# Bias tables read from repeated lines pair by pair, statistics per batch, and a reordered seam between attention and experts

### Which function is being tuned?

```python
# x: (8, 512, 128); 16 heads of 64; 8 experts with hidden size 352, top 2
sa, ca, ga, sb, cb, gb = split(silu(c) @ wmod)             # per batch; |ga|, |gb| at least 0.25, sign kept
h = layernorm(x) * (1 + ca) + sa
bias = rel_bias[buckets(k - q)]                            # depends on k - q only; constant beyond 91
attn = softmax((h @ Wq)(h @ Wk)^T / 4 + bias)
x = x + ga * (attn @ (h @ Wv)) @ Wo
h = layernorm(x) * (1 + cb) + sb
top2 = top_k(h @ Wg.T, 2)                                  # for each of 4096 tokens
x = x + gb * sum_over_top2(score * W3[e] @ (silu(W1[e] @ h) * (W2[e] @ h)))
```

### What was edited?

Start: each head's line is stored 23 times in DRAM, and partition p of a table reads from a copy and offset that give the order wanted, so that no matmul turns it. Tables are loaded per pair of heads on SyncE's queue, the later ones between the placements of the first slots; the row maxima of a pair wait for its tables. The far halves of the bias come from one matmul over all four key tiles. Statistics are made for batch 0 first and for each next batch inside the slots, sharing the instructions of the router's root. Gates are widened by four matmuls inside slot 0. A part of the inputs is loaded from ScalarE's queue.

Seam: the scatter of batch 6 begins inside the last slot, and three loads of rows go ahead of the block's end where it was eight. In the expert stage the residual, the statistics and the root of batch 7 are spread over tiles 1 to 8 and the root is made on VectorE alone (a start from the bits, four refinements); the routing follows seven tiles later than it did, in smaller steps. Of the outputs, two steps of batch 0 stay among the tiles where three whole batches did.

```diff
-NC, NSLICE, RING, FLIGHT = len(HCH), 4, 8, 6
+NC, NSLICE, RING, FLIGHT, AHEAD = len(HCH), 4, 8, 6, 3
...
+TURN = 16
+COPIES = P // TURN + TURN - 1
...
-    line_dram = nc.dram_tensor("line_dram", [H, NLINE], F32, kind="Internal").ap()
-    line_bf_dram = nc.dram_tensor("line_bf_dram", [H, N1], BF16, kind="Internal").ap()
+    line_dram = nc.dram_tensor("line_dram", [H, COPIES, N2], F32, kind="Internal").ap()
+    line_bf_dram = nc.dram_tensor("line_bf_dram", [H, COPIES, N1], BF16, kind="Internal").ap()
...
-                src = bass.AP(line_bf_dram.tensor, 0, [[1, P], [N1, H], [1, T1W]])
-                sp.dma_start(bias_qk[:, :, :], src).then_inc(in_qk, 16)
-                src = bass.AP(line_dram.tensor, N1, [[1, P], [NLINE, H], [1, BANDW]])
-                sp.dma_start(bias_kq[:, :, :], src).then_inc(in_kq, 16)
...
-                dve.wait_ge(in_x, 32)
-                for t in range(B * NT):
-                    src = x_all[:, t, :] if t < 16 else x_all2[:, t - 16, :]
-                    ins = nc.vector.bn_stats(stats1[:, t, :], src)
-                step(ins)
-                for t in range(B * NT):
-                    ins = nc.vector.bn_aggr(mean_var[:, t, :], stats1[:, t, :])
-                ins.then_inc(stats_ready, 1)
...
+                def tables(p):
+
+                    for h in (2 * p, 2 * p + 1):
+                        src = bass.AP(line_bf_dram.tensor, h * COPIES * N1 + P - 1,
+                                      [[N1 - TURN, P // TURN], [N1 - 1, TURN], [1, T1W]])
+                        sp.dma_start(bias_qk[:, h, :], src).then_inc(in_table[p], 16)
+                        src = bass.AP(line_dram.tensor, h * COPIES * N2 + P - 1,
+                                      [[N2 - TURN, P // TURN], [N2 - 1, TURN], [1, BANDW]])
+                        sp.dma_start(bias_kq[:, h, :], src).then_inc(in_table[p], 16)
...
+                for j, some in enumerate((slice(0, 4), slice(4, H))):
+                    heads = len(range(H)[some])
+                    sp.wait_ge(line_bf_ready, 1)
+                    sp.dma_start(line_bf_dram[some], lines_bf[some].unsqueeze(1).to_broadcast([heads, COPIES, N1])
+                                 ).then_inc(in_line[j], 16)
+                    sp.wait_ge(line_ready, 1)
+                    sp.dma_start(line_dram[some], lines[some].unsqueeze(1).to_broadcast([heads, COPIES, N2])
+                                 ).then_inc(in_line[j], 16)
+                sp.wait_ge(far_hi_ready, 1)
+                sp.wait_ge(far_lo_ready, 1)
+                for kt in range(NT):
+                    sp.dma_start(far_dram[:, kt::NT, :], o_sb[kt * H:(kt + 1) * H, 1:3, :]).then_inc(far_stored, 16)
+                sp.wait_ge(in_line[0], 32)
+                tables(0)
+                tables(1)
...
                 place_pair(0, 0)
+                sp.wait_ge(in_line[1], 32)
+                tables(2)
                 load_x(1)
                 place_pair(0, 1)
-                sp.wait_ge(gates_read, 1)
-                sp.dma_start(gate_dram, g_ffn).then_inc(gate_stored, 16)
+                tables(3)
                 for p in FIRST:
                     slot(0, p)
+                    tables(p + 4)
...
-                for i in range(RING):
+                for i in range(AHEAD):
...
+                        if h and (b, p) == (B - 1, NP - 1):
+                            find_slots(b - 1)
+                            send(b - 1, (0, 1, 2))
...
-                    if b >= 1 and p == 7:
+                    if b >= 1 and p == 7 and b < B - 1:
                         find_slots(b - 1)
-                        send(b - 1, (0, 1) if b < B - 1 else range(2 * NT))
+                        send(b - 1, (0, 1))
+                    if (b, p) == (B - 1, NP - 1):
+                        send(b - 1, range(3, 2 * NT))
...
+                def gates(r):
+
+                    act.wait_ge(gate_mm, r + 1)
+                    dst = (g_attn.rearrange("p b d -> p (b d)") if r < 2 else g_ffn)[:, r % 2 * S:(r % 2 + 1) * S]
+                    nc.scalar.activation(dst, PV, ACT.Copy).then_inc(gate_copied, 1)
...
-                for n in range(2 * H):
-                    act.wait_ge(qk_flip, n + 1)
-                    nc.scalar.activation(
-                        bias_qk[:, n // 2, n % 2 * T1W // 2:(n % 2 + 1) * T1W // 2],
-                        ps[:, 4 + n % 2, 0:T1W // 2], ACT.Copy).then_inc(qk_done, 1)
...
                 def aggregate(r):
-                    dve.wait_ge(r_stats, r + 1)
-                    dve.wait_ge(r_norm, r)
-                    for t in range(NT):
-                        ins = nc.vector.bn_aggr(mv2[:, t, :], stats2[:, t, :])
+                    n = r + 2
+                    if n < B:
+                        dve.wait_ge(x_landed, at(n, 16, 16))
+                        for t in range(NT):
+                            ins = nc.vector.bn_stats(stats2[:, 1, t, :], x_in[:, t, :])
+                        step(ins)
+                    if r >= 0:
+                        dve.wait_ge(r_stats, r + 1)
+                        dve.wait_ge(r_norm, r)
+                    for i in range(2)[both(r)]:
+                        for t in range(NT):
+                            ins = nc.vector.bn_aggr(mv2[:, i, t, :], stats2[:, i, t, :])
                     ins.then_inc(r_aggr, 1)
...
-                for h in range(H):
-                    dve.wait_ge(kq_flip, h + 1)
-                    nc.vector.tensor_copy(bias_kq[:, h, :], ps[:, h % 4, 0:BANDW]).then_inc(kq_done, 1)
-                dve.wait_ge(qk_done, 2 * H)
...
+                def gates(r):
+
+                    pe.wait_ge(rhs_ready, r + 1)
+                    pe.wait_ge(gate_copied, r) if r else pe.wait_ge(far_lo_ready, 1)
+                    nc.tensor.matmul(PV, ones_f[:, :], gate_rhs[:, r, :], start=True, stop=True).then_inc(gate_mm, 1)
...
-                for h in range(H):
-                    if h >= 4:
-                        pe.wait_ge(kq_done, h - 3)
-                    nc.tensor.matmul(ps[:, h % 4, 0:BANDW], flip_sb, bias_kq[:, h, :],
-                                     start=True, stop=True).then_inc(kq_flip, 1)
-                pe.wait_ge(qk_done, 2 * H)
...
-        PAIRS = ((0, 1), (2, 3), (4, 5, 6), (7,))
+        PAIRS = ((0,), (1, 2, 3), (4, 5, 6), (7,))
...
-        R_TURN, R_GATE, R_BACK, R_RANK = 3, 5, 7, 10
-        R_BEST, R_HOT, R_TAKE, R_PLACE = 7, 8, 9, 12
-        R_FIND, R_SEND, R_TABLE = 10, 11, 14
-        PADS, LOADS = 28, 10
-        EARLY_OUT = 3
+        R_NORM, R_TURN, R_GATE, R_BACK, R_RANK = 7, 10, 12, 14, 17
+        R_BEST, R_HOT, R_TAKE, R_PLACE = 14, 15, 16, 19
+        R_SEND, R_TABLE = 19, 21
+        PADS, LOADS = 35, 10
...
-                def routed_root():
-                    act.wait_ge(k.r_aggr, B)
-                    nc.scalar.activation(k.root_t[:, :], k.mv2[:, :, 1], ACT.Ln, bias=k.small[:, 5, 0:1]
-                                         ).then_inc(k.r_log, 1)
-                    act.wait_ge(k.r_log, B)
-                    nc.scalar.activation(k.root[:, :], k.root_t[:, :], ACT.Exp, scale=-0.5).then_inc(k.r_root, 1)
...
+                def root_start():
+
                     dve.wait_ge(k.r_stats, B)
                     for t in range(NT):
-                        ins = nc.vector.bn_aggr(k.mv2[:, t, :], k.stats2[:, t, :])
-                    ins.then_inc(k.r_aggr, 1)
+                        ins = nc.vector.bn_aggr(k.mv2[:, 0, t, :], k.stats2[:, 0, t, :])
+                    step(ins)
+                    step(nc.vector.tensor_scalar_add(temp, var, EPS))
+                    step(nc.vector.tensor_copy(shift, temp.bitcast(I32)))
+                    step(nc.vector.tensor_scalar(inv.bitcast(I32), shift, -0.5, float(HALF_BITS), ALU.mult, ALU.add))
...
-                residual()
+                gate_attention()
...
+                    if i == 1:
+                        residual()
+                    if i == 2:
+                        row_stats()
+                    if i == 3:
+                        root_start()
+                    if 4 <= i < 8:
                         refine_root()
+                    if i == 8:
+                        root_done()
...
-                    if i == TILES - EARLY_OUT:
+                    if i == R_TABLE + 8:
+                        late_sums()
+                    if i == R_TABLE + 9:
+                        late_rows()
+                    if i == TILES - 2:
                         dve.wait_ge(in_gate, 16)
                         dve.wait_ge(in_x1, 16 * L)
-                    if TILES - EARLY_OUT <= i < TILES:
-                        finish(i - (TILES - EARLY_OUT))
-                for b in range(EARLY_OUT, B):
-                    finish(b)
+                        add_pair(0)
+                    if i == TILES - 1:
+                        gate_pair(0)
+                add_base(0)
+                for b in range(1, B):
+                    add_pair(b)
+                    gate_pair(b)
```

(224 more changed lines are left out.)

301 lines of the change are left out of this document (115 added, 186 removed).

### What does the profiler show before the change?

The page is one execution under the profiler, slowest core; times in us unless marked ns, Lnnn a source line. Parts: engine busy times, 40 slices in busy tenths (PEclk is TensorE's granted clock), DMA queues, the critical chain, the costliest instruction groups (busy, mean ns, idle before and its releaser), DMA issues. The chain is left out here.

```text
span 1243.3 us, 20205 instructions
## 1 busy us (share of the span) xinstructions
PE 1146.6 (92%) x5632; PEld 650.1 (52%) x5632; DVE 928.6 (75%) x2543; ACT 731.2 (59%) x1210; POOL 739.4 (59%) x594
## 2 busy tenths in 40 slices
PE   4779999999999999999999999999999996899994
PEld 1345444544554464446444644464446443899993
DVE  4566896788678959885888589858985885565667
ACT  4526767566656656665766576756665663444441
POOL 0104765567766767675867586857685774364442
PEclk9779999999999999999999999999999998899996
DMA  6834464355454445553655364435463572143227
GB/s 189 256 79 105 110 146 117 93 129 117 115 125 115 112 108 128 126 129 78 149 134 117 73 164 115 116 96 136 113 147 94 117 203 75 53 130 79 63 66 222
DMA packets 110662, 150.34 MB, mean 121 GB/s; under 512 B 16605, under 2 KB 54766, under 8 KB 110474
## 3 DMA queue, kind: packets, MB, share of 16 engines
q1 hardware_dynamic: 102010, 138.03, 45.5%
q0 software_dynamic: 4320, 8.92, 2.1%
q10 hardware_dynamic: 4224, 2.10, 0.6%
HBM read 34.46 MB, written 14.82 MB: 40 GB/s over the span
## 5 line engine op out<-in xcount | busy, mean ns | idle before, releaser
L675 POOL TENSOR_TENSOR half_sum<-probs 128x1024 f32<-128x1024 f32 x126 | 299.1, 2374 | 204.4 <-ACT probs L829 196.7
L1004 DVE CUSTOM_DVE_ANT_0 ps<-ps,bias_qk 128x512 f32<-128x512 f32 x512 | 344.6, 715 | 69.2 <-PE ps L1314 65.4
L829 ACT ACTIVATE probs<-ps 128x1024 f32<-128x1024 f32 x256 | 257.3, 1022 | 51.1 <-DVE ps L1015 50.7
L1396 PE MATMUL ps<-probs,v_sb 128*64 128x512 f32 x1024 | 261.4, 611 | 0.0
L1015 DVE TENSOR_TENSOR ps<-ps,bias_kq 128x218 f32<-128x218 f32 (+1 forms) x512 | 198.3, 439 | 73.8 <-PE ps L1379 73.5
L680 POOL TENSOR_TENSOR key_sum<-half_sum 128x512 f32<-128x512 f32 x126 | 183.1, 1453 | 51.5 <-PE ps L1416 42.1
L1367 PE MATMUL ps<-qa,kab 128*128 128x512 f32 x512 | 169.8, 433 | 23.3 <-ACT probs L829 18.8
L1379 PE MATMUL ps<-qb,kab 128*128 128x512 f32 x512 | 154.0, 402 | 0.0
L1314 PEld LDWEIGHTS ps<-k_bf,q_bf 64*128 64x128 bf16 x512 | 24.5, 93 | 184.1 <-DVE row_max L1004 118.9
L1655 POOL DMA_INDIRECT y_dram<-y_sb,rows x71 | 68.6, 966 | 84.8 <-ACT y_sb L1676 82.1
L662 POOL TENSOR_TENSOR residue<-sums,inv_sum 128x512 f32<-128x512 f32 x63 | 80.4, 1277 | 60.3 <-ACT inv_sum L845 60.3
(11 more groups left out here) (249 smaller groups left out, 1936.6 us busy)
## 6 DMA issues: line engine op xcount, KB each, us to landing
kab<-k_hi SPq DMA_DIRECT2D x128, 256.0 KB
qa<-q_hi SPq DMA_DIRECT2D x256, 128.0 KB
kab<-k_lo SPq DMA_DIRECT2D x128, 128.0 KB
qb<-q_lo SPq DMA_DIRECT2D x128, 128.0 KB
rows<-rows_dram SPq DMA_DIRECT2D x71, 65.0 KB, 1.9
x_in<-x SPq DMA_DIRECT2D x16, 256.0 KB, 3.3
y_in<-y_dram SPq DMA_DIRECT2D x8, 512.0 KB, 6.8
bias_qk<-line_bf_dram SPq DMA_DIRECT2D x1, 3584.0 KB, 14.5
```

What stands on the lines that cost most here:

```text
L675: nc.gpsimd.tensor_tensor(half_sum[:, :], pr[:, 0:2, :].rearrange("p t s -> p (t s)"), pr[:, 2:4, :].rearrange("p t s -> p (t s)"), ALU.ad ...
L829: nc.scalar.activation(probs[:, p % 2, h, kt:kt + 2, :], ST[:, kt:kt + 2, :], ACT.Exp).then_inc(p_ready, 1)
L1004: nc.vector.tensor_tensor_reduce(out=MX[:, i % 2, :], in0=MX[:, i % 2, :], in1=bias_qk[:, (2 * p + h) % H, off:off + S], scale=1.0, scalar ...
L1396: ins = nc.tensor.matmul(PV[rows(h), :], v_sb[:, kt, n * DK:(n + 1) * DK], probs[:, p % 2, h, kt, :], start=kt == 0, stop=kt == NT - 1)
```

### What were the times without the change?

| | before |
|---|---|
| time, median of 3 | 1244.13 us (1241.55 to 1244.21) |
| profiled execution, its own time | 1245.14 us |
| its span | 1243.3 us |
| PE busy | 1146.6 us (92%) |
| DVE busy | 928.6 us (75%) |
| ACT busy | 731.2 us (59%) |
| POOL busy | 739.4 us (59%) |
| granted TensorE clock, mean | 0.968 |

### What happened to the run time?

Change in run time: +1.0%.

| | before | after |
|---|---|---|
| time, median | 1244.17 us (1241.55 to 1244.58) | 1256.35 us (1255.69 to 1256.58) |
| span of the profiled execution | 1243.3 us | 1254.2 us |
| PE, DVE busy | 92%, 75% | 89%, 73% |
| mean granted TensorE clock | 0.968 | 0.976 |

The ratio is 1.0102 (95% interval 1.0084 to 1.0119): the change makes the kernel 12.2 us slower, where 56 us less were forecast. Three marks that both traces have cut the span into four stretches: the first and the last gating of the attention output (VectorE, `x_out<-ps,g_attn`, at 226.4 and 946.7 us before, at 207.0 and 976.1 after) and the first transposition of rows in the expert stage (1059.0 and 1076.3).

What follows compares the result with a forecast made beforehand. Slots and tiles were taken as bound by the matmul, VectorE and ScalarE chain, the change acting where TensorE waits or does set-up. Savings 42 + 10 + 4 + 2 - 2 = 56 us gave 1188 us, range 1176 to 1202.

Steps and rivals of the forecast that it cites:

- the later slots follow at their old pace: Slots after the start: pace unchanged, so all 42 us gained before the first scores lie on the path.
- charged 2 us for everything added inside them: Slots: 2 us charged for statistics of seven batches, table loads in slots 0 to 3 and gate matmuls in slot 0.
- The way to slower: First slots and all 64: table loads delay placements 20 us, VectorE's chain adds 0.7 us a slot; 9 more, 1253 us.
- The start: Before the first scores: batch 0 normalised at 14 us, scores begin at about 42 instead of 84.13, 42 us less.
- The seam: Between the blocks: TensorE's standstill of 12.65 us falls to about 2.5 us, 10 us less.
- The expert stage and the outputs: Expert stage: 4 us less from root, residual and routing moved off the first tiles; last tiles: 2 us less.

### Why was the prediction wrong?

**The main cause.** The forecast was 1188 us, 56 less than before; 1256.35 were measured, 12.2 more. The cause is a new wait in the middle of the kernel. Once a batch, VectorE must have the next batch's input before it goes on with the bias and the row maxima, and SyncE issues that load behind the twelve placement DMAs of a pair, so that it lands 5.6 us too late (33.5 us in six batches). TensorE runs dry, its granted clock falls to a mean of 0.61 over the next 8 us (read at one of the six stops), and the batch period grows from 120.05 to 128.2 us: 48.8 us in all, of which 35.6 are TensorE standing still and 13.2 the same matmuls running longer. With the load and the store beside it issued ahead of those placements, and nothing else changed, the kernel took 1208.61 us. With that wait alone put into the old kernel, it took 1281.68 (one run) against 1244.01.

**The step that failed.** The prediction said that the later slots follow at their old pace and charged 2 us for everything added inside them, the statistics, the table loads and the gate matmuls. As work that was right: without the wait the six periods took 721.4 us against 720.3. The mistake was to price the statistics by their instructions and not to ask when their input arrives. Before, the statistics of all batches were made at the start and the input of a batch was first read from its buffer when it was normalised, 36.6 us behind the issue of its load (240.0 to 276.6 us for batch 2); the change moved the first reader ahead to slot 2 of the batch before, to a point that VectorE reaches 1.9 us before the load is even issued (218.78 against 220.66 us), and the data lands 3.1 us after that.

**The way to slower.** The prediction named table loads on the queue, and 0.7 us more in each of 64 slots, as the way to a slower kernel. The pace did suffer, but in one slot of eight, by 8.1 us, and from the position of one DMA. The 1253 us that it gave for that case lie near the measured 1256.35 by luck: from the first scores to the first gating of the attention output, where the table loads run, the changed kernel took 140.6 us against 142.3 before, so no 20 us were lost there, and without the wait the work added to the slots cost 1.1 us in six batches.

**The start.** 42 us were forecast; 17.7 were gained at the first scores (66.40 us where 84.13 was before and 42 forecast), and 19.4 up to the first gating. The parts that were close: normalising at 12.5 us (14 forecast), far halves on the queue at 21.3 (22), eight table loads in 7.2 us (7) and the placements in 7.9 (8.7). What failed was the queue between them. The four stores of the far halves took 17.04 us of issue, for which the sum had no term (22 + 7 + 8.7 = 37.7, taken as 40, leaves 2.3), as they stood behind stores that repeat 4 and 12 heads' lines 23 times; four small loads (`kab<-key_sum`) took 3.11 that no term held either; and the scores came 9.8 us after the last placement where 2 were assumed. Of these 9.8, 3.3 are the landing, and 6.5 (59.88 to 66.40) the keys of pair 1 and the last row maxima of pair 0. The kernel before has the same chain in its trace, 6.5 us long (77.66 to 84.13), so that term could have been read:

```profile
77.66 0.60 ACT L803 ACTIVATE k_hi<-ps 128x512 fp32r<-128x512 f32 x1 [12.51 <-PE ps L1291]
```

With the load issued early, and the stores for heads 4 to 15 issued later as well, the far stores took 5.91 us, and the kernel 1202.71 against 1208.61 us. So this was a second failed step, and enough for a miss by itself: without the wait the kernel still took 1208.61 us, above the range's 1202. The Trainium skill, "DMA: Bandwidth & Descriptors", "Why a DMA increments its semaphore by 16 and not by 1", says that a DMA is spread over the largest number of engines up to 16 that divides the slowest dimension of both sides, which would be 4 of 16 for four heads and 12 for twelve. The trace agrees in size, with a mean DMA share of 0.23 (4 of 16 are 0.25) and then 0.71 (12 of 16 are 0.75).

```profile
13.00:17.00 4.00, 3.79 (x10) 1.75 (x10) 1.27 (x10) 0.69 (x2) 0.00 (x0) 1.00 0.23 24
18.00:32.00 14.00, 3.85 (x8) 1.77 (x8) 5.14 (x10) 3.76 (x6) 9.30 (x16) 1.00 0.71 75
```

These are two stretches of the changed kernel, the last two columns being the DMA share and GB/s. In the first the stores from four partitions go out, 183.8 and 156.3 KB. At its 24 GB/s they take about 14 us, by my estimate, so in the second a rest of them goes out beside the stores from twelve, 551.5 and 469 KB. The tables wait behind both.

**Seam and experts.** The seam was to give 10 us and gave 12.1, as TensorE stood 0.47 us where 2.5 were left to it; with the old seam put back the kernel took 13.7 us more (1222.34 against 1208.61). The expert stage and the outputs were to give 6 and gave 6.4, by the traces alone; that part was not undone by itself. Without the wait the sum of the stretches is 19.4 + 12.1 + 6.4 - 1.1 = 36.8 us, and the kernel without it has a span of 1206.4 us, 36.9 less than before.

### What carries over to other kernels?

When a change moves the first reader of a buffer forward, price the arrival and not the instruction: find the load's issue on its queue, add the time to landing, and compare that with the new reader's place in its engine's order. So a load that a busy engine will wait for goes ahead of the bulk on its queue as soon as its buffer is free; here that was worth 47.7 us. A saving in the set-up counts once, a wait in a loop counts in every round, and here it took TensorE's clock with it.

### What did the runs show of the hardware?

- A stop of VectorE cost more than its length. Six waits of 32.3 us in sum, with no added work, put into the old kernel, lengthened the way from first to last gating by 39.2 us; TensorE's busy time for the same matmuls rose from 698.3 to 710.6 us, at a granted clock of 0.57 in the 8 us behind one stop.
- Stores that write each partition's line 23 times moved 24 GB/s from 4 partitions, and 75 GB/s once those from 12 were under way, and they held the issues behind them on the same queue: four stores of 64 KB took 17.04 us to issue, and 5.91 us with the two stores from 12 partitions out of the way.
